# A fused attention and recurrent layer: exponentials, mix, state's products, cell and attended taken apart into two parts each, with a place of their own in the attention's slots

### What is the reference?

```python
def _L0_conv_ref(x, Wq, bq, Wk, bk, Wv, bv, Wo, bo):     # x: 64x64 pixels x 256 channels an image
    q = relu(x @ Wq + bq); k = relu(x @ Wk + bk); v = relu(x @ Wv + bv)      # 4096 x 32 each
    attn = softmax(einsum('bnd,bmd->bnm', q, k))
    return relu(einsum('bnm,bmd->bnd', attn, v) @ Wo + bo)

def _L0_ffn_ref(x, U_i, V_i, b_i, ...):                  # a recurrence over the 4096 tokens
    def step(h, c):
        i = sigmoid(xi + h @ V_i); g = tanh(xg + h @ V_c); o = sigmoid(xo + h @ V_o)
        c = h * c + i * g
        return o * tanh(c), c
...
x = x + _L0_conv_ref(_ln_c(x), ...)
t = _to_tokens(x)
t = t + _L0_ffn_ref(_ln_t(t), ...)
```

### What does the change do?

The two exponentials of a chunk become two functions: the f32 one now comes first in ScalarE's slot and the f16 one after it, each with its own semaphore. The mix is split into four matmuls of the high part and then four of the low part, where they alternated before. The state's products are split into high and low products with other work between, the cell into the input gate (slot 3) and the sum (slot 4), and the attended tile into scaling (slot 4) and adding (slot 5). GpSimd's three small operations for the root have entries of their own. LEAD goes from 5 to 4, statistics, roots, norm and transposition of a tile go one slot later, and the 28 input products of a tile, all in one slot before, go into three. The order of calls in each engine's slot changes with them. In the stage before the attention, some calls are exchanged. The number of arithmetic instructions of the attention stays as it is.

```diff
-    MIX_LAG = 2
+    HIGH_LAG, MIX_LAG = 2, 2
     FULL, PARTS = 3, 5
 
-    LEAD = 5
-    WHEN = {'copy_mix': (2, 1), 'turn_mix': (3, 1), 'copy_turned': (4, 0), 'project': (4, 2), 'attended': (4, 0), 'stats': (5, 2), 'roots': (6, 1), 'norm': (8, 0), 'turn_tokens': (9, 2), 'high': (11, 1), 'low': (10, 1), 'turn_max': (6, 0), 'row': (6, 2)}
-    STEP = {'state': 2, 'output': 3, 'gates': 3, 'cell': 3, 'tanh': 5, 'hidden': 5, 'inputs_o': 3, 'o_gate': 5}
-    GATE_INPUTS = ((-3, 0, 28),)
+    LEAD = 4
+    WHEN = {'copy_mix': 2, 'turn_mix': 3, 'copy_turned': 4, 'project': 4, 'attended': 4, 'stats': 6, 'roots': 7, 'norm': 9, 'turn_tokens': 10, 'high': 11, 'low': 10, 'turn_max': 6, 'row': 6, 'added': 5, 'root': 7, 'shifted': 7}
+    STEP = {'state': 2, 'output': 3, 'gates': 3, 'cell': 3, 'tanh': 5, 'hidden': 5, 'inputs_o': 3, 'o_gate': 5, 'cell_sum': 4, 'hidden_lo': 5, 'state_lo': 2}
+    GATE_INPUTS = ((-3, 0, 23), (-2, 23, 24), (-1, 24, 28))
 
 
...
                 if 0 <= t < GROUPS:
+                    low_row(keys, g_kf, 2, g_keys, g_keys_low, t)
+                if 0 <= t < GROUPS:
                     low_row(queries, g_qf, 1, g_queries, g_queries_low, t)
-                if 0 <= t < GROUPS:
-                    low_row(keys, g_kf, 2, g_keys, g_keys_low, t)
...
-            def state_roots(a):
+            def scaled_variance(a):
                 if a == 0:
                     pool.wait_ge(var_scaled, 1)
                 pool.wait_ge(l_stats, a + 1)
                 wait(pool, l_normed, a)
                 pool.tensor_scalar(l_rstd[:, :], l_mv[:, 1:2], eps[:, 1, 0:1], var_by[:, :], ALU.add, ALU.mult).then_inc(l_rstd_ready, 1)
+
+            def state_root(a):
                 pool.wait_ge(l_rstd_ready, 3 * a + 1)
                 pool.tensor_tensor(l_rstd[:, :], l_rstd[:, :], minus_half[:, 0:1], ALU.pow).then_inc(l_rstd_ready, 1)
+
+            def state_shift(a):
                 pool.wait_ge(l_rstd_ready, 3 * a + 2)
                 pool.tensor_scalar(l_shift[:, :], l_mv[:, 0:1], l_rstd[:, :], -1.0, ALU.mult, ALU.mult).then_inc(l_rstd_ready, 1)
 
 
             def low_weights(u, c):
                 k = CHUNKS * u + c
+                pool.wait_ge(high_done, k + 1)
                 pool.wait_ge(exp_done, k + 1)
                 wait(pool, mixed_chunk, k - PARTS + 1)
                 pool.tensor_tensor(probs_lo[:, k % PARTS, :], probs[:, k % FULL, :], probs_hi[:, k % PARTS, :], ALU.subtract).then_inc(low_done, 1)
 
+            def slot(u, c):
+                if u < TILES:
+                    low_weights(u, c)
+                for a in token_at("roots", u, c):
+                    scaled_variance(a)
+                for a in token_at("root", u, c):
+                    state_root(a)
+                for a in token_at("shifted", u, c):
+                    state_shift(a)
+
             for u in range(TILES + 2):
                 for c in range(CHUNKS):
-                    for a in token_at("roots", u, c, 0):
-                        state_roots(a)
-                    if u < TILES:
...
@@ -584,21 +595,25 @@
                     low_parts(t + 1)
                 if t == -1:
                     projection_weights()
-                if t == 11:
-                    maximum(0)
+                if t == -3:
+                    projection_peaks()
                 if 0 <= t < GROUPS:
                     store_values(t)
-                if t == -3:
-                    projection_peaks()
             for c in range(LEAD):
                 read_peak(1, c)
 
...
             def attended(a):
+                attended_scaled(a)
+                attended_added(a)
+
+            def attended_scaled(a):
                 dve.wait_ge(projected, a + 1)
                 V.reciprocal(rsum[:, :], misc[:, 0:1]).then_inc(tail_chain, 1)
                 dve.wait_ge(tail_chain, 2 * a + 1)
                 V.tensor_scalar(misc[:, 1:C + 1], misc[:, 1:C + 1], rsum[:, :], 0.0, ALU.mult, ALU.max).then_inc(tail_chain, 1)
+
+            def attended_added(a):
                 dve.wait_ge(tail_chain, 2 * a + 2)
                 V.tensor_tensor(x_all[:, a, :], misc[:, 1:C + 1], x_all[:, a, :], ALU.add).then_inc(t_ready, 1)
...
-            def cell_state(sig, n, kept=False):
+            def input_gate(sig, n, kept=False):
 
                 i_of = z_gates(n)[:, 0:S] if kept else i_g[:, :]
                 dve.wait_ge(sig.ig_act, n + 1)
                 V.scalar_tensor_tensor(i_of, t_ig[:, 0:S], 1.0, t_ig[:, S:2 * S], ALU.add, ALU.mult).then_inc(sig.i_g_ready, 1)
+
+            def cell_sum(sig, n, kept=False):
+                i_of = z_gates(n)[:, 0:S] if kept else i_g[:, :]
                 dve.wait_ge(sig.i_g_ready, n + 1)
                 dve.wait_ge(sig.hc_ready, n + 1)
                 V.tensor_tensor(two_c[:, :, :].rearrange("p k b -> p (k b)"), i_of,
                                 hc[:, :, :].rearrange("p k b -> p (k b)"), ALU.add).then_inc(sig.c_ready, 1)
...
+            def shifted(n):
+                moved = n == WARM - 1
+                return (slice(0, SEGS - 1), slice(1, SEGS)) if moved else (slice(0, SEGS), slice(0, SEGS))
+
+            def kept_hidden(n):
+
+                src, dst = shifted(n)
+                dve.wait_ge(first.o_act, n + 1)
+                dve.wait_ge(first.c_act, n + 1)
+                if n == WARM - 1:
+                    for state in (h_hi, h_lo, hc):
+                        V.memset(state[:, :, 0:1], 0.0)
+                V.scalar_tensor_tensor(h_hi[:, :, dst], t_o[:, :, src], 1.0, z_tanh[:, :, src], ALU.add, ALU.mult).then_inc(first.h_hi_ready, 1)
+                V.scalar_tensor_tensor(z_hidden, t_o[:, :, :], 1.0, z_tanh, ALU.add, ALU.mult).then_inc(first.h_ready, 1)
+
+            def kept_low(n):
+
+                src, dst = shifted(n)
+                dve.wait_ge(first.h_ready, n + 1)
+                V.tensor_tensor(h_lo[:, :, dst], z_hidden[:, :, src], h_hi[:, :, dst], ALU.subtract).then_inc(first.h_lo_ready, 1)
+                if n >= WARM - 1:
+                    state = warm_h[:, :, :] if n == WARM - 1 else h_all[:, :, n % L, :]
+                    V.scalar_tensor_tensor(state, t_o[:, :, :], 1.0, z_tanh, ALU.add, ALU.mult)
+                V.scalar_tensor_tensor(hc[:, :, dst], z_hidden[:, :, src], 0.5, two_c[:, :, src], ALU.mult, ALU.mult).then_inc(first.hc_ready, 1)
+                if n == WARM - 1:
+                    V.tensor_copy(warm_c[:, :, :], two_c[:, :, :])
...
-            def tokens(u, c, stage):
-                for a in token_at("low", u, c, stage):
-                    token_low(a)
-                for a in token_at("attended", u, c, stage):
-                    attended(a)
-                for a in token_at("stats", u, c, stage):
-                    token_stats(a)
-
             def slot(u, c):
                 if c == CHUNKS - LEAD and u + 1 < TILES:
                     maximum(u + 1)
                 for tile, k in peak_of(u, c):
                     read_peak(tile, k)
+                for a in token_at("low", u, c):
+                    token_low(a)
                 for n in step_at("cell", u, c):
-                    cell_state(first, n, kept_step(n))
-                tokens(u, c, 2)
-                tokens(u, c, 1)
+                    input_gate(first, n, True)
+                for a in token_at("stats", u, c):
+                    token_stats(a)
+                for n in step_at("cell_sum", u, c):
+                    cell_sum(first, n, True)
+                for a in token_at("attended", u, c):
+                    attended_scaled(a)
+                for a in token_at("added", u, c):
+                    attended_added(a)
                 for n in step_at("hidden", u, c):
-                    first_hidden(n)
-                tokens(u, c, 0)
+                    kept_hidden(n)
+                for n in step_at("hidden_lo", u, c):
+                    kept_low(n)
...
-            def exponential(u, c):
+            def exp_high(u, c):
                 k = CHUNKS * u + c
                 act.wait_ge(scored, k + 1)
                 wait(act, mixed_chunk, k - PARTS + 1)
-                A.activation(probs_hi[:, k % PARTS, :], score_ps[k % 2][:, :], ACT.Exp, bias=LN_SHIFT, scale=score_scale)
+                A.activation(probs_hi[:, k % PARTS, :], score_ps[k % 2][:, :], ACT.Exp, bias=LN_SHIFT, scale=score_scale).then_inc(high_done, 1)
+
+            def exp_full(u, c):
+                k = CHUNKS * u + c
+                act.wait_ge(scored, k + 1)
                 wait(act, low_done, k - FULL + 1)
                 A.activation(probs[:, k % FULL, :], score_ps[k % 2][:, :], ACT.Exp, bias=LN_SHIFT, scale=score_scale).then_inc(exp_done, 1)
 
...
+            def slot(u, c):
+                for a in token_at("copy_turned", u, c):
                     copy_turned(a)
-                for a in token_at("high", u, c, stage):
-                    token_high(a)
-                for a in token_at("norm", u, c, stage):
-                    token_norm(a)
```

(164 more changed lines are left out.)

1 line of the change is left out of this document (removed).

### Where does the old version spend its time?

How to read it: one execution, slowest core, us unless ns; L and a number is a source line. 1 busy time by engine, 2 the same in 40 slices (tenths; PEclk the granted TensorE clock), 3 DMA queues, 4 the chain that set the end, 5 groups by cost and what they waited for, 6 DMA issues and landing times.

```text
span 626.8 us, 25401 instructions; the slowest of 8 cores (624.8 to 626.8 us)
## 1 busy us (share of the span) xinstructions
PE 547.8 (87%) x10325; PEld 465.3 (74%) x10325; DVE 508.2 (81%) x1834; ACT 451.3 (72%) x1187; POOL 367.8 (59%) x404
## 2 busy tenths in 40 slices
PE   0688466899999999999999999999988899999993
PEld 0465144688777878887887778778878899999993
DVE  2796489688888888888888888888866798888885
ACT  1699265888888888888888888888886344544542
POOL 7266355888887888788788878887885000000000
PEclk9999665899999999999999999999999999999997
DMA  6900000000000000000000000000000121111111
GB/s 138 247 9 3 0 1 0 3 3 2 4 3 2 3 4 3 3 3 3 3 3 4 3 2 3 3 3 3 2 3 4 27 57 35 28 32 34 30 27 28
DMA packets 12809, 11.99 MB, mean 19 GB/s; under 512 B 2705, under 2 KB 12690, under 8 KB 12690
## 3 DMA queue, kind: packets, MB, share of 16 engines
q1 hardware_dynamic: 12258, 10.33, 7.3%
q10 hardware_dynamic: 432, 0.02, 0.0%
HBM read 6.15 MB, written 4.19 MB: 16 GB/s over the span
## 4 chain that ended last, share of the span: by engine, by line
POOL 43%; PE 26%; issue 14%; DVE 8%; ACT 6%; POOLq 0%; DVEq 0%; ACTq 0%
POOL probs_lo L355 38%; PE bank L1126 10%; PE bank L1163 6%; PE bank L1185 3%; DVE chunk_max L518 3%; POOL l_rstd L346 2%; PE bank L1047 2%; POOL l_rstd L344 2%; PE bank L998 1%; PE bank L1200 1%; ACT g_n L841 1%; ACT g_qf L825 1%; ACT probs L865 1%; PE bank L1147 1%; PE bank L1062 1%
## 5 line engine op out<-in xcount | busy, mean ns | idle before, releaser
L355 POOL TENSOR_TENSOR probs_lo<-probs,probs_hi 128x512 f16<-128x512 f32 x256 | 293.3, 1162 | 72.6 <-ACT probs L865 70.2
L518 DVE TENSOR_REDUCE chunk_max<-bank 128x1 f32<-128x512 f32 x256 | 175.2, 684 | 41.9 <-PE bank L1047 41.6
L863 ACT ACTIVATE probs_hi<-bank 128x512 f16<-128x512 f32 x256 | 154.7, 604 | 11.8 <-PE bank L1062 10.7
L865 ACT ACTIVATE probs<-bank 128x512 f32<-128x512 f32 x256 | 156.3, 611 | 0.0
L1126 PE MATMUL bank<-l_hi,U_lo 128*128 128x128 f16 x672 | 131.2, 219 | 0.0
L1126 PE MATMUL bank<-l_hi,U_hi 128*128 128x128 f16 x672 | 129.9, 219 | 0.0
L1126 PE MATMUL bank<-l_lo,U_hi 128*128 128x128 f16 x672 | 129.9, 219 | 0.0
L1047 PE MATMUL bank<-keys,queries 128*128 128x512 f16 x256 | 103.9, 406 | 26.0 <-DVE chunk_max L518 18.8
L1062 PE MATMUL bank<-queries,keys 128*128 128x128 f16 x1024 | 102.6, 224 | 10.0 <-ACT probs L865 9.5
L1073 PE MATMUL bank<-vals,probs_hi 128*128 128x66 f16 x1024 | 94.1, 193 | 0.3 <-POOL probs_lo L355 0.3
L1075 PE MATMUL bank<-vals,probs_lo 128*128 128x33 f16 x1024 | 90.3, 181 | 0.0
(11 more groups left out here) (200 smaller groups left out, 1443.2 us busy)
## 6 DMA issues: line engine op xcount, KB each, us to landing
x_all<-in_x_dram SPq DMA_DIRECT2D x16, 256.0 KB, 9.7
out_dram<-y_out SPq DMA_DIRECT2D x64, 64.0 KB, 2.1
V_raw<-in_L_ffn_V_i_dram SPq DMA_DIRECT2D x1, 256.0 KB, 9.5
U_raw<-in_L_ffn_U_i_dram SPq DMA_DIRECT2D x1, 256.0 KB, 8.9
V_raw<-in_L_ffn_V_c_dram SPq DMA_DIRECT2D x1, 256.0 KB, 8.3
U_raw<-in_L_ffn_U_c_dram SPq DMA_DIRECT2D x1, 256.0 KB, 8.1
V_raw<-in_L_ffn_V_o_dram SPq DMA_DIRECT2D x1, 256.0 KB, 7.5
U_raw<-in_L_ffn_U_o_dram SPq DMA_DIRECT2D x1, 256.0 KB, 7.2
```

Of the source, the lines that this page charges most:

```text
L355: pool.tensor_tensor(probs_lo[:, k % PARTS, :], probs[:, k % FULL, :], probs_hi[:, k % PARTS, :], ALU.subtract).then_inc(low_done, 1)
L518: V.tensor_reduce(chunk_max[:, c:c + 1], (peak_ps if u else first_peak_ps)[:, :], AX.X, ALU.max).then_inc(peak_read, 1)
L863: A.activation(probs_hi[:, k % PARTS, :], score_ps[k % 2][:, :], ACT.Exp, bias=LN_SHIFT, scale=score_scale)
L865: A.activation(probs[:, k % FULL, :], score_ps[k % 2][:, :], ACT.Exp, bias=LN_SHIFT, scale=score_scale).then_inc(exp_done, 1)
```

### What were the times without the change?

| | |
|---|---|
| median of 3 runs | 629.25 us (627.77 to 629.73) |
| profiled execution | 628.63 us, span 626.8 us |
| attention's slots, about | 100 to 480 us |
| PE busy | 547.8 us, 87% |
| DVE busy | 508.2 us, 81% |
| ACT busy | 451.3 us, 72% |
| POOL busy | 367.8 us, 59% |
| chain that ended last | POOL 43%, PE 26%, issue 14%, DVE 8%, ACT 6% |

### What was expected?

The prediction took TensorE's work in the attention as the bound, with 19.07 us idle to recover at most. An estimated third, 6.4 us, gave 629.25 - 6.4 = 622.8 us, between 612 and 634.

### What happened to the run time?

Faster: a run takes 1.5% less time than it did.

The changed kernel takes 620.5 us against 629.49 us in the same comparison: a ratio of 0.9849, interval 0.9821 to 0.9877, so about 9.5 us or 1.5% less (the two medians differ by 9.0 us; the ratio is used throughout). One of its four runs, at 667.02 us, was disturbed and is not in the ratio.

What follows compares the result with a forecast made beforehand.

Steps and rivals of the forecast that it cites:

- TensorE sets the pace in the attention: Attention, 110 to 460 us: TensorE has most work, busy 330.93 of 350 us, ahead of ScalarE at 303.11.
- At most 19.07 us of idle time can be had, a third of it comes back: TensorE in the attention: a new order can recover at most its 19.07 us idle; an estimated third, 6.4 us, returns.
- The normalisation's wait of 7.3 us goes: State's normalisation: its 7.3 us wait for GpSimd's shift should go, as it moves behind a later slot's exponentials.
- The scores' wait of 11.0 us shrinks because the split mix covers a late low part: Score products' weight load, waiting 11.0 us for exponentials: high mix products need no GpSimd result, covering part of late low parts.
- The maxima's wait of 30.4 us stays: TensorE's weight load for peaks waits 30.4 us for VectorE's maxima; one PSUM bank still holds them, so this stays.
- Five input products moved make the longest slot a little shorter: Five of a tile's 28 input products move one and two slots on, shortening the longest slot a little; no us given.
- a full exponential that comes first and waits for the subtraction holds everything, 635.5 us: Late subtraction holds both exponentials and score products: 0.2 us a tile over 32 tiles, 635.5 us; slower by over 0.3%: 0.22.

Runs made afterwards that it cites:

- all parts joined: Changed kernel with exponentials, mix, state's products, cell sum and attended put together again; slots, lead, normalisation's place and spread inputs stay as changed: 629.66 us, ratio 0.9999.

### Why was the prediction right, and which of its steps were not?

The prediction was 622.8 us, faster, with a range of 612 to 634 us. Measured were 620.5 us against 629.49 us, a ratio of 0.9849 (0.9821 to 0.9877). The direction and the range held; of the reasons some did not.

**The main cause.** TensorE runs its program in order and waits in it for the other engines; the change takes one such wait away and keeps the next from taking its place. The wait taken away is that of the score products for the exponentials, 11.0 us before and 1.0 us after between 110 and 460 us, because ScalarE's normalisation no longer stands ahead of the exponentials. By itself this is worth only 3.2 us (ratio 0.9949): the next product, of a chunk's maxima, goes into one PSUM bank that VectorE must have read first, and its wait grows from 30.4 to 42.1 us. In the changed kernel that wait stays at 31.1 us, and two further moves are needed for it: VectorE's sum of the recurrent cell stands one slot behind the input gate, and five of 28 input products leave the longest slot. Undone singly in the changed kernel, the sum costs 6.9 us (ratio to the kernel before 0.9958 instead of 0.9849) and the maxima's wait is 41.8 us; the spread of the inputs costs 6.7 us (0.9956), and that wait is 35.7 us with 4.6 us more at the state's high products. The three moves alone, in the kernel before, gave 5.4 us of the 9.5 (0.9914, 0.9885 to 0.9943). What gives the other 4.1 us was not told apart; the lead of four, the statistics one slot later and the other splits are in it.

The 6.9 us are what the sum's place is worth in the changed order, and cannot be read as a share of the 9.5. There VectorE's small operations for the row's maximum, moved by the lead of four, lie between the same two reads as the input gate: from read to read it is 1.56 us in the mean of 27 tiles, and 1.90 us with the sum there too, and TensorE's wait behind it grows from 0.06 to 0.41 us a tile. In the kernel before those operations came one read earlier, and at this place of the tile gate and sum had a stretch of 1.16 us. All waits of TensorE's weight loads between 110 and 460 us were 47.9 us before, 34.8 us after, 43.2 us with the cell's sum put back and 43.1 us with the inputs together.

**"TensorE sets the pace in the attention": right.** After the change the chain of waits says so itself, with 72% on TensorE, and 235 chunks instead of 229 pass in 350 us. The Trainium skill, "Perfetto Trace Analysis", section "Optimization Strategy", says to find the gaps on the engine that matters and the semaphore that each waits for; here the gaps of the weight loads led to the cause, while the chain before named GpSimd with 43%.

**"At most 19.07 us of idle time can be had, a third of it comes back": the size was near, the measure was wrong.** The idle time by TensorE's busy column did not fall. It is 350 - 327.89 = 22.11 us after, while the kernel became 9.5 us faster. Most matmuls of the attention stay busy for 0.18 to 0.40 us in the trace and the next one starts 0.03 to 0.23 us after their start, so short gaps hide in the overlap. The waits of the weight loads fell by 13.1 us. They are no sure measure either: with the three moves alone they were still 46.1 us, at a gain of 5.4 us. That the forecast of 6.4 us came as near to 9.5 us as it did is luck: no row gave the third.

**"The normalisation's wait of 7.3 us goes": right, and it is about a third of the gain.** It fell to 0.8 us. Moved alone in the kernel before, behind the exponentials of its slot, the normalisation gave 3.2 us (ratio 0.9949, 0.992 to 0.9977).

**"The scores' wait of 11.0 us shrinks because the split mix covers a late low part": right in the row, wrong in the reason.** The wait fell to 1.0 us. It went likewise with the normalisation moved alone and the mix whole, so ScalarE's order removed it. And most of it came back behind it: the wait for the maxima rose from 30.4 to 42.1 us in that kernel.

**"The maxima's wait of 30.4 us stays": right in the number, and this hid a term that decides.** It was 31.1 us after. But in the changed order it stays only with the cell's sum moved: with the sum alone put back it is 41.8 us. The prediction names the splits of the mix and of the state's products and not that of the cell. It looked at what TensorE and ScalarE gain and left out what VectorE does between two reads of the bank. The Trainium skill, "Perfetto Trace Analysis", section "Optimizing Scalar/DVE Operations", says that where Scalar or Vector are not saturated but cause bubbles elsewhere, "breaking up instructions may allow work to be completed sooner". Here no instruction was broken up; two of them were set apart, and for that the traces agree in direction: VectorE is busy 298.12 of 350 us with the two apart and 299.43 with them together, and TensorE's waits for it are 31.1 and 41.8 us.

**"Five input products moved make the longest slot a little shorter": right, and much undersized.** It was given no term of its own; undone in the changed kernel, it costs 6.7 us.

**The other side, "a full exponential that comes first and waits for the subtraction holds everything, 635.5 us": did not come.** The scores wait 1.0 us in all for the exponentials, and no wait of ScalarE's exponentials for GpSimd shows up among the waits. By the code the full exponential waits for the subtraction three chunks back (three buffers, FULL = 3), not two. What it costs when both exponentials are held shows with the normalisation put ahead of them again in the changed kernel: ScalarE waited 1.1 us for GpSimd's shift each time, and the kernel took 652.55 us. The price of 635.5 us that was named for this side also lies outside the stated range, which ended at 634.

What stays open: with all parts joined the kernel takes 629.66 us (ratio 0.9999), with the cell's sum alone joined 0.9958. Of the 0.0041 between them, 2.6 us, the intervals overlap slightly (0.9972 to 1.0026 and 0.9941 to 0.9976), so it may be less or nothing; which of mix, state's products, exponentials and attended holds it, if any, was not told apart. Nor was the lead of four or the later statistics run alone.

### What carries over to other kernels?

In a schedule of slots in which one engine runs in order through several others' results, a wait that is taken away can become the next wait: here one of 11.0 us turned into 11.7 us more at the next product, and only 3.2 us were left. So price a move by the wait that stands behind it, and look on the other engines at what lies between two releases of a shared bank. Moving one short instruction out of such a stretch can be worth much (6.9 us here), though no work is taken away; what it is worth depends on what else the new order puts there. For TensorE, read the waits before its weight loads beside 100% less its busy share, and neither alone: the idle time by the busy column rose from 19.07 to 22.11 us while the kernel became faster, and the waits fell only from 47.9 to 46.1 us in a kernel that was 5.4 us faster.

### What did the runs show of the hardware?

The same VectorE instruction of the input gate, 128x128 f32 into PSUM, took 281 to 858 ns with a median of 334 ns in the attention of the kernel before, and it stretches with GpSimd's subtraction (L355):

```profile
300.38 0.28 DVE L622 SCALAR_TENSOR_TENSOR bank<-t_ig 128x128 f32<-128x128 f32 x1
...
305.83 1.16 POOL L355 TENSOR_TENSOR probs_lo<-probs,probs_hi 128x512 f16<-128x512 f32 x1
306.50 0.65 DVE L622 SCALAR_TENSOR_TENSOR bank<-t_ig 128x128 f32<-128x128 f32 x1
```

Of its 54 executions between 110 and 460 us, the 27 that began while no subtraction ran took 0.28 to 0.29 us. The 27 that began during one took 0.38 to 0.86 us, and each ended 0.15 to 0.16 us after the subtraction did, as here: 306.50 + 0.65 = 307.15 and 305.83 + 1.16 = 306.99. So what GpSimd does at that moment is part of the time between two reads. No run moved the subtraction alone to try it.

Two chips ran the kernel before at 629.02 us and 631.72 us, 2.7 us apart, where some of the effects here are 3 to 7 us; this is why each is told by its ratio to the kernel before on its own chip.
